# Last product in a fused attention and gated MLP block: tiles 16 deep written in place, paced loads, weights in eight parts, reciprocals of 26 blocks by small DMAs, V units moved

### Which function is being tuned?

```python
xn = _layernorm(x)
# attention, all on xn
q = split_heads(xn @ Wq) + pos
k = split_heads(xn @ Wk) + pos
v = split_heads(xn @ Wv)
scores = jnp.einsum('bhqd,bhkd->bhqk', q, k) * DIM_K ** (-0.5)
scores = jnp.where(causal_mask[None, None], m_inf, scores)
attn = jax.nn.softmax(scores, axis=-1)
s = jnp.einsum('bhqk,bhkd->bhqd', attn, v).transpose(0, 2, 1, 3).reshape(B, S, E) @ Wo
# gated MLP, on xn
h = jax.nn.silu(xn @ wg.T) * (xn @ wu.T)
g = _silu(h @ wd.T)
out = x + s * g
```

### What was edited?

- Tiles of the last product: g and x are loaded into rings of 16 buffers instead of 8; VectorE writes its results into the buffers of g (the separate output buffers are gone). The first 8 pairs of loads are issued in the seventh pair, paced by its scores, the next 8 from the eighth pair's projections on. A buffer's reload waits for its store on the queue.
- Wo is loaded in eight transfers during the seventh pair, into the place of a V buffer that is free by then.
- In the eighth pair two tiles run 6 of 8 parts early, in batches 3 and 6; all 24 tiles of the first three column blocks run in its batches (21 before). Of the last block's 8 tiles, five run 7 of 8 parts ahead of the last block's scaling, in PSUM banks of their own; the rest of them follows.
- For the first 26 of 32 blocks the reciprocal is no longer made on ScalarE: VectorE copies the sums, four small DMAs bring them to 128 x 16 elements, VectorE adds and inverts 128 x 8, one DMA stores them to DRAM and two broadcast them back. The block is scaled 7 batches after its sums instead of 4. The last 6 blocks keep Ln and Exp.
- V units: the sixth pair runs 8 instead of 16, and the seventh 8 instead of none, ahead of its projections. V units and K columns come in another order.

The diff, cut (declarations of semaphores, the waits that follow from the order of K, and the old body of `spread_out` are left out):

```diff
@@ -156,12 +156,9 @@
-    kq = [("k", p, g) for g in range(8)] + [("q", p, g) for g in range(NJ)]
     out = []
-    for i, u in enumerate(kq):
-        out.append(u)
-        if i % 4 == 3:
-            out.append(("n", p, i // 4))
+    for i, (kind, first) in enumerate((("k", 4), ("k", 0), ("q", 0))):
+        out += [(kind, p, first + g) for g in range(4)] + [("n", p, i)]
     return out + [("b", p, 0)]
...
@@ -169,7 +166,7 @@
-def spread_pair(p, v_units):
+def spread_pair(p, v_units, v_first=False):
...
@@ -179,8 +176,8 @@
         room = (left + todo) / (batches[-1] - b + 1) - base_time(b)
-        if not n_v:
-            room = max(room, todo / max(1, batches[-4] - b))
+        if not n_v or v_first:
+            room = max(room, todo / max(1, batches[-3] - b))
         last, ended = b == batches[-1], False
...
@@ -217,32 +215,32 @@
-def spread_out(units, batches, starts):
...
+def spread_out(units, ahead, batches, starts):
+    todo = sum(parts(u) * time_of(u) for u in units) - len(ahead) * 6 * 0.216
+    units = [[u, 6 if i < len(ahead) else 0] for i, u in enumerate(units)]
+    for (u, _), b in zip(units, ahead):
+        FILL[b].append((u, 0, 6))
     for b in batches:
...
+        while units:
+            u, lo = units[0]
+            n = EC - lo if b == batches[-1] else min(EC - lo, max(0, round(room / 0.216)))
+            if b < starts[u[1]]:
+                n = min(n, 7 - lo)
+            if n <= 0:
                 break
...
+            room -= n * 0.216
+            todo -= n * 0.216
+            units[0][1] += n
+            if units[0][1] == EC:
+                units.pop(0)
+    assert not units
+V_ORDER = [c for m in range(OT) for c in (m, OT + m)]
 FIRST = []
...
@@ -256,34 +254,41 @@
 for _p in range(NP - 1):
-    spread_pair(_p, [("v", _p // 2 + 1, c) for c in range(16 * (_p % 2), 16 * (_p % 2) + 16)]
-                if _p < 6 else [])
+    spread_pair(_p, [("v", _p // 2 + 1, c) for c in V_ORDER[16 * (_p % 2):16 * (_p % 2) + 16]]
+                if _p < 5 else [("v", 3, c) for c in (V_ORDER[16:24] if _p == 5 else V_ORDER[24:32])],
+                _p == 6)
 STRIPS = True
+FAR = NJ * (NP - 2) + 2
 END_B = PB * (NP - 1)
-spread_out([("o", q, e) for q in range(3) for e in range(EC)][:3 * EC - 3],
+spread_out([("o", q, e) for q in range(3) for e in range(EC)], [END_B + 3, END_B + 6],
            range(END_B + 9, NBATCH), [END_B + 9, END_B + 15, END_B + 26])
-LATE = [(("o", 2, _e), 0, EC) for _e in range(EC - 3, EC)]
-END = [(("o", 3, _e), 0, EC) for _e in range(EC)]
+EARLY = [(("o", 3, _e), 0, EC - 1) for _e in range(2)]
+LATE = [(("o", 3, _e), 0, EC - 1) for _e in range(2, 5)]
+END = [(("o", 3, _e), EC - 1 if _e < 5 else 0, EC) for _e in range(EC)]
 UNIT = {}
-for _u, _lo, _hi in FIRST + [x for f in FILL for x in f] + LATE + END:
+for _u, _lo, _hi in FIRST + [x for f in FILL for x in f] + END:
     if _hi == parts(_u):
...
 for _n in range(len(UNIT)):
-    _bank = _n % 4 if _n < N_FIRST else _n % 2
+    _end = _n - UNIT[("o", 3, 0)]
+    _bank = _n % 4 if _n < N_FIRST else 2 + _end if 2 <= _end < 6 else _n % 2
     BANK.append(_bank)
...
 def kq_ready(p):
-    return 1 + max(UNIT[("k", p, 7)], UNIT[("q", p, NJ - 1)])
-def v_ready(p):
-    return 1 + UNIT[("v", p // 2, NT - 1)]
+    return 1 + max(UNIT[("k", p, 3)], UNIT[("q", p, NJ - 1)])
+def v_ready(p, j):
+    return 1 + max(UNIT[("v", p // 2, c + 4 * j + 3)] for c in (0, OT))
+OTHERS_READ = 1 + max(UNIT[("k", NP - 1, 7)], UNIT[("v", NP // 2 - 1, NT - 1)])
...
@@ -321,6 +326,7 @@
     gsp = nc.dram_tensor("g_spill", [E, OWN], F32, kind="Internal").ap()
+    inv = [nc.dram_tensor(f"inverse{i}", [128, 8], F32, kind="Internal").ap() for i in range(2)]
     x_rows = [d["x_own"][n * 128:(n + 1) * 128, :] for n in range(OT)] + \
...
@@ -361,16 +367,17 @@
-    wo = halves(at("wo_s", XN, [EC * E]), EC)
-    os_ = [at(f"os{i}", XN + 16384 + 2048 * i, [512], F32) for i in range(8)]
-    gs = [at(f"gs{i}", XN + 32768 + 2048 * i, [512], F32) for i in range(8)]
-    xs = [at(f"xs{i}", XN + 49152 + 2048 * i, [512], F32) for i in range(8)]
+    wo = halves(at("wo_s", H + 73728, [EC * E]), EC)
+    gs = [at(f"gs{i}", XN + 32768 * (i < 8) + 2048 * (i % 8), [512], F32) for i in range(16)]
+    xs = [at(f"xs{i}", XN + 16384 + 32768 * (i < 8) + 2048 * (i % 8), [512], F32) for i in range(16)]
...
     powers = at("powers", SMALL + 1152, [4], F32)
+    parts_in = [at(f"parts_in{i}", SMALL + 3424 + 64 * i, [16], F32) for i in range(2)]
+    inverse = at("inverse_s", SMALL + 3552, [8], F32)
     norm = at("norm", SMALL + 1184, [4], F32)
...
@@ -459,23 +469,56 @@
                     rows, cols = out_unit(i)
-                    sync.dma_start(out=gs[i % 8][:], in_=gsp[rows, cols]).then_inc(g_landed[i % 8], 16)
-                    sync.dma_start(out=xs[i % 8][:], in_=d["x_t"][rows, cols]).then_inc(xt_landed[i % 8], 16)
+                    sync.dma_start(out=gs[i % 16][:], in_=gsp[rows, cols]).then_inc(g_landed[i % 16], 16)
+                    sync.dma_start(out=xs[i % 16][:], in_=d["x_t"][rows, cols]).then_inc(xt_landed[i % 16], 16)
...
+                def inverse_moved(blk):
+                    d = den[blk % 2]
+                    sync.wait_ge(sm_read, blk + 1)
+                    if blk >= 2:
+                        sync.wait_ge(part_done, blk - 1)
+                    for odd in range(2):
+                        for hd in range(2):
+                            row = 64 * odd + 32 * hd
+                            sync.dma_start(out=parts_in[blk % 2][64 * hd:64 * hd + 64, 8 * odd:8 * odd + 8],
+                                           in_=d[row:row + 1, :].rearrange("p (a b) -> p a b", b=8)
+                                           ).then_inc(den_moved, 16)
+                    sync.wait_ge(rec_done, blk + 1)
+                    sync.dma_start(out=inv[blk % 2], in_=inverse[:]).then_inc(inv_stored, 16)
+                    sync.wait_ge(inv_stored, 16 * (blk + 1))
+                    if blk >= 1:
+                        sync.wait_ge(ao_done, blk)
+                    row = inv[blk % 2].rearrange("(h p) f -> h (p f)", h=2)
+                    for pair in range(2):
+                        sync.dma_start(out=rs[64 * pair:64 * pair + 64, :],
+                                       in_=row.unsqueeze(1).broadcast_to([2, 32, 512])
+                                       ).then_inc(inv_landed, 16)
+                for blk in range(FAR):
+                    inverse_moved(blk)
+                sync.wait_ge(fill_full, OTHERS_READ)
+                for i in range(8):
+                    sync.wait_ge(sc_done, PAIR * (NP - 2) + 36 + 4 * i)
+                    load(i)
                 sync.wait_ge(fill_full, kq_ready(NP - 1))
-                for i in range(8):
+                for i in range(8, 16):
+                    if i >= 10:
+                        sync.wait_ge(sc_done, PAIR * (NP - 1) + 2 * (i - 9))
                     load(i)
...
                     sync.wait_ge(out_ready, i + 1)
-                    sync.dma_start(out=d["out_t"][rows, cols], in_=os_[i % 8][:]
-                                   ).then_inc(out_stored[i % 8], 16)
-                    if i + 8 < 4 * EC:
-                        load(i + 8)
-                for i in range(8):
-                    sync.wait_ge(out_stored[i], 16 * EC // 2)
+                    sync.dma_start(out=d["out_t"][rows, cols], in_=gs[i % 16][:]
+                                   ).then_inc(out_stored[i % 16], 16)
+                    for m in range(4 * EC - 16):
+                        if min(2 * m + 2, m + 10) == i:
+                            sync.wait_ge(out_stored[m], 16)
+                            load(m + 16)
+                for i in range(16):
+                    sync.wait_ge(out_stored[i], 16 * 2)
...
@@ -525,10 +568,12 @@
                         duo = (p + 3) // 2
-                        gpsimd.wait_ge(fill_full, 1 + UNIT["v", duo - 2, NT - 1])
+                        gpsimd.wait_ge(fill_full, 1 + UNIT[("v", duo - 2, NT - 1)])
                         gpsimd.dma_start(out=wv[duo % 2][:], in_=d["wv"][duo]).then_inc(wv_landed[duo % 2], 16)
-                gpsimd.wait_ge(fill_full, kq_ready(NP - 1))
-                gpsimd.dma_start(out=wo, in_=wo_rows).then_inc(wo_landed, 16)
+                gpsimd.wait_ge(av_done, PAIR * (NP - 2))
+                for rc in range(NP):
+                    gpsimd.wait_ge(sc_done, PAIR * (NP - 2) + 6 + 4 * rc)
+                    gpsimd.dma_start(out=wo[:, rc, :], in_=wo_rows[:, rc, :]).then_inc(wo_landed, 16)
...
@@ -624,7 +669,11 @@
                         if lo == 0:
-                            tensor.wait_ge(wo_landed, 16)
+                            tensor.wait_ge(wo_landed, 16 * NP)
+                            tensor.wait_ge(ao_done, NJ * (NP - 2))
+                        if lo <= 6 < hi:
+                            tensor.wait_ge(ao_done, NJ * (NP - 1))
+                        if hi == EC:
```

(84 more changed lines are left out.)

### Where does the old version spend its time?

The page is one execution under the profiler, slowest core; times in us unless marked ns, Lnnn a source line. Parts: engine busy times, 40 slices in busy tenths (PEclk is TensorE's granted clock), DMA queues, the critical chain, the costliest instruction groups (busy, mean ns, idle before and its releaser), DMA issues.

```text
span 1348.2 us, 37221 instructions; the slowest of 8 cores (1332.1 to 1348.2 us)
## 1 busy us (share of the span) xinstructions
PE 1261.6 (94%) x14677; PEld 597.1 (44%) x14677; DVE 592.7 (44%) x1211; ACT 733.5 (54%) x802; POOL 36.7 (3%) x62
## 2 busy tenths in 40 slices
PE   3899999999999999999999999999999998887897
PEld 1444444444444444574444444444444444332333
DVE  5735465554421111354444353443544544434436
ACT  1321221212111111019889888898888988999661
POOL 2000000000000000000000000000000000000000
PEclk9899999999999999999999999999999999999999
DMA  9414433426135353210010110100101001027886
GB/s 253 125 26 61 103 79 58 99 32 94 25 55 101 74 100 71 48 26 9 3 18 2 18 18 3 18 3 3 18 3 18 3 3 18 2 33 176 194 212 204
DMA packets 31303, 81.17 MB, mean 60 GB/s; under 512 B 3744, under 2 KB 3872, under 8 KB 31008
## 3 DMA queue, kind: packets, MB, share of 16 engines
q0 software_dynamic: 7520, 28.31, 14.2%
q1 hardware_dynamic: 23184, 50.37, 13.7%
q10 hardware_dynamic: 432, 0.10, 0.0%
HBM read 90.31 MB, written 16.78 MB: 79 GB/s over the span
## 4 chain that ended last, share of the span: by engine, by line
PE 79%; ACT 9%; issue 6%; DVE 3%; DMA 2%; ACTq 0%; DVEq 0%; POOL 0%; SPq 0%; POOLq 0%
PE sc L555 16%; PE pf L602 10%; PE sc L646 10%; PE sc L579 8%; ACT ex L766 8%; PE av L666 7%; PE pf L610 6%; PE pf L632 4%; PE av L555 4%; PE sm L555 4%; PE av L579 4%; PE sm L685 3%; DMA wgu<-wgu 1%; DMA xo<-x_own 1%; ACT xn L718 1%
## 5 line engine op out<-in xcount | busy, mean ns | idle before, releaser
L766 ACT ACTIVATE ex<-sc,bias 128x1024 bf16<-128x1024 f32 x544 | 573.8, 1110 | 140.7 <-PE sc L646 138.0
L555 PE MATMUL sc<-xn,wgu 128*128 128x512 bf16 x1024 | 233.5, 386 | 5.4 <-ACT xn L718 4.0
L646 PE MATMUL sc<-qq,kk 64*128 64x512 bf16 (+3 forms) x1280 | 190.6, 349 | 27.6 <-ACT ex L766 24.3
L602 PE MATMUL pf<-xn,wqk_s 128*32 128x512 bf16 (+1 forms) x2736 | 192.3, 381 | 0.0
L666 PE MATMUL av<-ex,vv 128*32 128x512 bf16 (+3 forms) x2560 | 172.7, 349 | 13.6 <-DVE ex L918 10.2
L555 PEld LDWEIGHTS sc<-xn,wgu 128*128 128x128 bf16 x1024 | 100.9, 99 | 128.3 <-issue 14.4
L646 PEld LDWEIGHTS sc<-qq,kk 64*128 64x128 bf16 x1280 | 56.2, 93 | 171.4 <-issue 166.6
L735 ACT ACTIVATE tg<-sc 128x512 f32<-128x512 f32 x64 | 38.2, 597 | 165.4 <-PE sc L555 165.4
L610 PE MATMUL pf<-wv,xn 128*32 128x256 bf16 (+1 forms) x3200 | 123.6, 274 | 0.6
L579 PE MATMUL sc<-h,wd 128*128 128x512 bf16 x528 | 115.8, 379 | 0.0
L685 PE MATMUL sm<-ex,ones_s 128*32 128x512 bf16 (+3 forms) x1280 | 111.0, 349 | 0.0
(11 more groups left out here) (87 smaller groups left out, 965.5 us busy)
## 6 DMA issues: line engine op xcount, KB each, us to landing
wgu<-wgu POOLq DMA_DIRECT2D x24, 512.0 KB, 6.8
xo<-x_own SPq DMA_DIRECT2D x16, 512.0 KB, 16.8
xr<-x_oth SPq DMA_DIRECT2D x16, 512.0 KB, 5.9
g_spill<-ag SPq DMA_DIRECT2D x32, 256.0 KB, 3.6
gs<-g_spill SPq DMA_DIRECT2D x32, 256.0 KB, 8.1
xs<-x_t SPq DMA_DIRECT2D x32, 256.0 KB, 9.0
out_t<-os SPq DMA_DIRECT2D x32, 256.0 KB, 5.5
wd<-wd POOLq DMA_DIRECT2D x8, 768.0 KB, 8.4
```

The source lines that it names most:

```text
L555: mm = tensor.matmul(dst, wgu[hc % 4][:, first + ec * 128:first + (ec + 1) * 128], xn_group(q)[:, ec, :], start=(ec == 0), stop=(ec == EC ...
L602: mm = tensor.matmul(dst[lane, :], wqk[:, at0 + lane.start:at0 + lane.stop], xn_group(g)[:, ec, :], start=(ec == 0), stop=(ec == EC - 1))
L646: mm = tensor.matmul(sc[k % 2][:, hd * 512 + c0:hd * 512 + c0 + w], kk[p % 2][hd * 64:(hd + 1) * 64, slot * 128:(slot + 1) * 128], qq[p % ...
L766: scalar.activation(ex[k % 8][:], sc[k % 2][:], AF.Exp, scale=SM, bias=bias[:, NJ * p + j:NJ * p + j + 1]).then_inc(exp_done, 1)
```

### What were the times without the change?

| | us |
|---|---|
| median of 3 executions | 1346.23 (1343.1 to 1347.86) |
| profiled execution, its own time | 1349.7 |
| its span, the slowest of 8 cores (core 2) | 1348.2 |
| spans of the other cores | 1332.1 to 1344.8 |
| granted TensorE clock of the cores | 0.991 to 0.997 |
| TensorE busy | 1261.6 (94%) |
| ScalarE busy | 733.5 (54%) |
| VectorE busy | 592.7 (44%) |

### What was expected?

TensorE paces the pairs with projections, except the seventh, and the eighth once tiles fill it; then a serial tail. Gains 6 + 7 + 3 + 4 + 6 = 26 us, less 2 for transfers: 1322 us predicted, range 1309 to 1336.

### Did it help?

Change in run time: +2.3%.

| | before | after |
|---|---|---|
| median of 4 executions, us | 1344.66 | 1376.12 |
| ratio, 95% interval | | 1.0228 (1.0194 to 1.0262) |
| profiled span, slowest core, us | 1348.2 | 1375.8 |
| granted clock of the cores | 0.991 to 0.997 | 0.977 to 0.987 |
| ScalarE busy, us | 733.5 | 696.1 |

What follows compares the result with a forecast made beforehand.

Steps and rivals of the forecast that it cites:

- for transfers: Whole kernel: 2 us discounted for transfers from the summed gain of 26 us.
- counter-case: Scaling of 26 blocks: small transfers come late, VectorE stalls 1.5 us each, costing 39 us, about 1361 us; slower 0.07.
- The relief of ScalarE: Pairs paced by TensorE: ScalarE loses 7.5 us of work a pair, short waits shrink about 1 us, 6 over six pairs.
- The V units: Eight units move from sixth pair to seventh: sixth 7 us shorter, seventh absorbs them in TensorE's idle, ends 3 us earlier.
- The eighth pair: Sixteen buffers, earlier weights and loads return 7 us; three more tiles cost some 3 net; so 4 us shorter.
- The end: Serial tail after the last block's scaling, 23.5 us: some 8 less, early pieces give back 2, so 6 us shorter.

### Why was the prediction wrong?

It said 1322 us (1309 to 1336) and gave 0.07 to slower; the median was 1376.12 us, 2.3% slower than before.

**The main cause: the broadcast of the inverted sums.** For each of 26 blocks two DMAs read one 4 KB stretch of DRAM, each of its two 2 KB rows 64 times, to fill 128 partitions. Those 128 packets start over 5.5 us, and where VectorE waits for them the block's scaling follows 7.6 us after the issue (median of the 151 waits of all cores; 7.4 to 9.2 for 8 in 10). VectorE stood 62.0 us for them on the slowest core, the masks behind it came late, and TensorE's values waited 38.5 us for VectorE, for 10.2 before. After most such stalls the granted clock fell to 0.5, that is 1.2 GHz: for 30.7 us per core in the first seven pairs, for none before. With the broadcast left out the kernel took 1329.1 us; with transfers of the same size from 64 distinct rows each 1336.4 us; from one 4 KB stretch that nothing writes 1377.2 us; from eight rows per transfer 1334.4 us. With all reciprocals back on ScalarE it took 1346.2 us. And this part of the change alone, put into the kernel before, took 1372.1 us.

The accounts close. Without the broadcast the seven pairs sum to 598.0 us, with it to 643.4. Of the 45 us between, 33 are idle time of TensorE (21.1 us without, 53.7 with, as medians of the cores) and 13 are longer busy time for the same work (576.8 and 589.4 us), which is what the half clock cost.

The Trainium skill, page "TensorE: Matmul & The Clock Gate", section "HAM oscillation — how this bites in real kernels", takes time at the low clock times (1 − 1.2/2.4) as its cost; for 30.7 us that is an estimate of 15.4, and the traces show 12.6, somewhat less. The page "DMA: Bandwidth & Descriptors" of the Trainium skill, section "Anatomy of one DMA — SWDGE (gpsimd) path", gives a transfer a fixed part of about 2 us and its bytes at 436 GB/s, for gpsimd's path; for 128 KB that is an estimate of 2.3 us. The transfers from distinct rows, issued by SyncE, landed after 2.9 to 4.0 us (each core's median), above it; the broadcast from one stretch, whose packets alone start over 5.5 us, does not follow it at all, and the measurement decides.

**The step that failed first: where the transfers end.** The prediction discounted 2 us "for transfers" and named the late chain only as its strongest counter-case: 1.5 us at each of 26 blocks, 39 us, 1361 us. It had the mechanism and gave it a chance of 0.07, without adding up the chain. The diff itself gave the slack: a block is inverted 4 batches after its sums and scaled 7 after, so three batches, 7.8 us at 2.6 us each, for a store, its landing and a broadcast; in the trace VectorE reached the scaling 8.0 us after the reciprocal began (median). Where it then waited, the chain from the reciprocal to the scaling took 9.7 us (median; 9.2 to 11.9 for 8 in 10). Comparing the chain's length with that slack, and not ScalarE's saved time with its load, was the sum to make. The counter-case itself came 15 us short. The late broadcasts cost 47 us and not 39 (1376.1 against 1329.1 with them left out), some 13 of it by the clock, which the counter-case had not counted; and without them the kernel took 1329 us and not the 1322 from which it counted.

**The relief of ScalarE, forecast at 1 us a pair, was right in kind and too small.** With the broadcast left out the first five pairs take 85.0, 86.6, 86.6, 86.2, 86.2 us, where the kernel with all reciprocals on ScalarE takes 87.2, 87.8, 87.9, 87.7, 87.7: 1.2 to 2.2 each, and 11 us over the seven pairs.

**The V units, forecast at 7 us in the sixth pair and 3 in the seventh, did next to nothing.** With the reciprocals on ScalarE the sixth pair fell by 2.3 us and the seventh grew by 1.7. The forecast had read a window of 88 us, cut, as the length of the seventh pair; it held the last 9 us of the sixth and lacked the last 4.5 of the seventh. From exponential to exponential the seventh took 83.5 us, not 88 (before, core 2; length, busy time of TensorE, its weight loads, VectorE and ScalarE):

```profile
1129.00:1212.50 83.50, 71.41 (x1040) 27.91 (x1038) 34.77 (x83) 76.78 (x81) 0.91 (x1) 1.00 0.09 13
```

And the forecast counted moved work of TensorE at its full length. With the reciprocals on ScalarE, TensorE's busy time fell by 6.3 us in the sixth pair (84.4 to 78.1, medians of the cores) and rose by 6.7 in the seventh (71.4 to 78.1), much as forecast; but ScalarE was busy 77 us in each of these pairs of 85, and the two engines waited for each other in turn (in the sixth, on one quiet core, TensorE 5.0 us for exponentials and ScalarE 6.7 us for scores). With ScalarE relieved as well (72.1 us busy, the broadcast left out) the sixth fell to 82.3 us.

**The eighth pair, forecast 4 us shorter, became longer.** 93.9 before, 99.0 with the reciprocals on ScalarE, 96.9 without the broadcast. Three more tiles run inside it: on the two quickest cores TensorE is busy 87.9 us there with the reciprocals on ScalarE, for 83.1 and 84.8 before. The stalls that the forecast wanted to win back were those of the slowest core (104.4 us for its eighth pair, with two waits of 2.2 and 3.3 us that the trace puts down to issue), where the two quickest had 92.6. Such a core is there after the change too: 104.0 us on the slowest core with the reciprocals on ScalarE, with two such waits of 3.5 us together. So the deeper rings did not remove them; what causes them is not shown.

**The end, forecast 6 us shorter, was 4 to 5 us shorter**: 30.8 to 26.5 us from the last exponential, 23.5 to 18.5 from the last scaling. That step held.

### What carries over to other kernels?

Where work moves from an engine to a chain of DMAs, add up the chain (issue, landing, store, broadcast) and hold it against the distance to its consumer, in batches; if it is longer, an engine that runs in program order passes the wait on to all that stands behind it, as VectorE did here, and the stalls can bring TensorE's clock down on top. Don't count work taken off one engine at its full length where another is nearly as busy: here 6.3 us off TensorE gave 2.3, with ScalarE busy 77 us of 85. Don't fill 128 partitions from one small stretch of DRAM: here the packets of the same 256 KB started over 5.5 us from two rows of 2 KB and over 2.3 us or less from eight rows and more, and that alone was worth 40 us of 1376. Take the length of a stage between two events of the same kind, never from a window cut by eye.

### What did the runs show of the hardware?

- 128 packets of 2 KB, half of them from each of two adjacent 2 KB rows of DRAM, start over 5.5 us (41 to 61 GB/s on one core); from 8 rows in each transfer over 2.3 us, from 64 over 2.2 us (up to 236 GB/s). Whether the rows had just been stored made no difference. What in the memory limits it is not shown; all eight cores did this at about the same time, each from its own copy in the kernel itself, and a run on fewer cores was not tried.
- After a stall of TensorE of 4.4 us the granted clock fell from 1.00 to 0.56 in the mean of the next 3.9 us. In the first seven pairs the kernel after had 5 to 9 waits of TensorE above 2.5 us per core and 30.7 us at 1.2 GHz. Behind 47 of the 55 such waits on its eight cores the clock was low; some of its 59 falls, though, came with no wait above 0.3 us shortly before, and what brought those is not shown. In the kernel before, where no wait of TensorE in those pairs was above 0.9 us on any core, the clock never fell there.
- 30.7 us at 1.2 GHz made TensorE's busy time 12.6 us longer for the same work (576.8 to 589.4 us).
